# A selective scan on eight cores: the gate's product moves from VectorE to GpSimd, and the step sizes' running sums come one pair later

### Which function is being tuned?

```python
h = concat([s4d_kernel(...), txt], axis=1)                  # (4, 640, 1024)
# mixer, D = 2048 channels, N = 16 states, applied to layernorm(h)
u, gate = split(x @ W_in.T, 2)                              # two times 2048 channels
u = silu(conv(u) + conv_b)
dt, Bm, Cm = split(u @ Wx.T, [64, 80]); each through rmsnorm
delta = softplus(dt @ Wdt.T + dt_bias)
state = exp(delta * A) * state + (delta * u) * Bm           # one step per token
y = sum over n of state * Cm + u * D_param
y = y * silu(gate)                                          # silu(g) = g * sigmoid(g)
h = h + y @ W_out.T
h = h + low_rank_experts(layernorm(h))                      # top 16 of 64
```

### Which lines change?

ScalarE first copies g from PSUM into `s_gate`, ahead of the three activations. GpSimd multiplies that copy by the sigmoid, in place, ahead of the third drive product of the next chunk (`GATE_BEHIND = 4`, state 4), where VectorE did it behind the chunk's last pair. TensorE's next use of the bank waits for the copy and the first activation instead of the gate's product. `SPANS_AT` goes from state 8 to state 10: VectorE forms the next chunk's step sizes and running sums behind the sixth scan of a chunk, not the fifth.

```diff
-        SPANS_AT, GATE_AT = 8, N - 1
+        SPANS_AT, GATE_AT, GATE_BEHIND = 10, N - 1, 4
...
             def gate_sigmoid(part, c):
                 if part == 0:
                     act.wait_ge(g_mm, c + 1)
+                    need(act, y_ok, c)
+                    act.copy(s_gate[:], g_ps).then_inc(g_cp, 1)
+                elif part == 1:
                     need(act, g_used, c)
                     act.activation(g_sig, g_ps, ACT.Exp, scale=-1.0).then_inc(g_act, 1)
-                elif part == 1:
+                elif part == 2:
...
                     if n == GATE_AT - 2:
-                        for part in range(3):
+                        for part in range(4):
                             gate_sigmoid(part, c)
...
+            def gate(c):
+                pool.wait_ge(g_cp, c + 1)
+                pool.wait_ge(g_act, 3 * (c + 1))
+                pool.tensor_tensor(s_gate[:], s_gate[:], g_sig, ALU.mult).then_inc(g_used, 1)
...
+                    if n == GATE_BEHIND and c:
+                        gate(c - 1)
...
+            gate(DC - 1)
...
-            def gate(c):
-                dve.wait_ge(g_act, 3 * (c + 1))
-                need(dve, y_ok, c)
-                dve.tensor_tensor(s_gate[:], g_ps, g_sig, ALU.mult).then_inc(g_used, 1)
...
-                    if n == N - PAIR:
-                        gate(c)
...
                 if half == FULL_SLOTS:
                     need(pe, wdt_ld[c % 2], DMA * (c // 2))
-                    need(pe, g_used, c - 1)
+                    need(pe, g_cp, c - 1)
+                    need(pe, g_act, 3 * (c - 2) + 1)
                     need(pe, dl_cp, 2 * c)
```

More of the change, by code:

```diff
@@ L771, in scan_part @@
         dl_act = {half: sem(f"dl_act_{half}") for half in (FULL_SLOTS, WARM_SLOTS)}
-        names = ("sc_set dl_mm dl_cp dl_add r_ok du_ok wexp_ok fexp_ok drive_ok warm_ok scan_ok prod_ok sum_ok g_mm g_act g_used "
+        names = ("sc_set dl_mm dl_cp dl_add r_ok du_ok wexp_ok fexp_ok drive_ok warm_ok scan_ok prod_ok sum_ok g_mm g_cp g_act g_used "
                  "diag_ok y_ok unit_mm unit_cp").split()
-        (sc_set, dl_mm, dl_cp, dl_add, r_ok, du_ok, wexp_ok, fexp_ok, drive_ok, warm_ok, scan_ok, prod_ok, sum_ok, g_mm, g_act, g_used,
+        (sc_set, dl_mm, dl_cp, dl_add, r_ok, du_ok, wexp_ok, fexp_ok, drive_ok, warm_ok, scan_ok, prod_ok, sum_ok, g_mm, g_cp, g_act, g_used,
          diag_ok, y_ok, unit_mm, unit_cp) = (sem(x) for x in names)
```

### What did one profiled run look like?

How to read it: one execution, slowest core, us unless ns; L and a number is a source line. 1 busy time by engine, 2 the same in 40 slices (tenths; PEclk the granted TensorE clock), 3 DMA queues, 4 the chain that set the end, 5 groups by cost and what they waited for, 6 DMA issues and landing times. The chain is left out here.

```text
span 704.8 us, 8511 instructions; the slowest of 8 cores (695.1 to 704.8 us)
## 1 busy us (share of the span) xinstructions
PE 600.4 (85%) x2306; PEld 336.0 (48%) x2306; DVE 612.2 (87%) x1190; ACT 417.1 (59%) x1011; POOL 414.2 (59%) x190
## 2 busy tenths in 40 slices
PE   5979999999866687687598898898888679998997
PEld 5824444478643354343344444454454345454543
DVE  4999898749837999999999999999999999996722
ACT  2560113225337678777878888888888788761210
POOL 0180000021509989979879989989989989861100
PEclk9989999999986869988989999999999999999999
DMA  8131233147735006100000110200103200004401
GB/s 250 51 122 60 75 102 93 60 149 203 195 77 140 33 0 233 40 1 32 33 1 32 31 63 30 76 19 32 33 0 106 107 4 27 1 0 123 165 31 45
DMA packets 25624, 50.66 MB, mean 72 GB/s; under 512 B 5136, under 2 KB 13608, under 8 KB 25192
## 3 DMA queue, kind: packets, MB, share of 16 engines
q1 hardware_dynamic: 24712, 47.02, 21.8%
q10 hardware_dynamic: 864, 3.10, 1.5%
HBM read 48.18 MB, written 1.92 MB: 71 GB/s over the span
## 5 line engine op out<-in xcount | busy, mean ns | idle before, releaser
L988 POOL TENSOR_TENSOR drive<-du,raw_bc 128x1280 f32<-128x1280 f32 (+1 forms) x97 | 263.3, 2730 | 32.6 <-DVE pair L1026 21.0
L1026 DVE TENSOR_TENSOR_SCAN pair<-pair,drive 128x642 f32<-128x642 f32 x96 | 144.0, 1500 | 0.4 <-issue 0.4
L1156 PE MATMUL y_ps<-s4T,ident 128*128 128x320 f32 x256 | 91.1, 482 | 44.0 <-DVE s4T L1032 43.9
L900 ACT ACTIVATE pair<-span,a_par 128x320 f32<-128x320 f32 x256 | 124.9, 518 | 0.0
L638 PE MATMUL u_ps<-xnT,w_place 128*128 128x512 f32 (+1 forms) x352 | 114.6, 485 | 7.7 <-ACT raw_bc L299 5.2
L1156 PE MATMUL y_ps<-prod,ident 128*128 128x320 f32 x256 | 89.5, 475 | 21.4 <-DVE prod L1032 21.4
L891 ACT ACTIVATE warm_decay<-span,a_par 128x320 f32<-128x320 f32 x128 | 66.8, 522 | 44.9 <-DVE warm_decay L1020 44.9
L1156 PEld LDWEIGHTS y_ps<-s4T,ident 128*128 128x128 f32 x256 | 49.0, 205 | 90.0 <-DVE s4T L1032 70.9
L1098 PE MATMUL dt_ps<-xnT,w_g_sb 128*128 128x320 f32 x256 | 88.1, 455 | 0.0
L638 PEld LDWEIGHTS u_ps<-xnT,w_place 128*128 128x128 f32 x352 | 57.6, 193 | 61.8 <-issue 52.0
L988 POOL TENSOR_TENSOR w_place<-du,raw_bc 128x1280 f32<-128x1280 f32 x32 | 78.4, 2450 | 4.1 <-DVE pair L1026 3.7
(11 more groups left out here) (254 smaller groups left out, 889.5 us busy)
## 6 DMA issues: line engine op xcount, KB each, us to landing
w_place<-in_w_u SPq DMA_DIRECT2D x31, 512.0 KB, 4.0
w_g_sb<-in_w_g SPq DMA_DIRECT2D x16, 512.0 KB, 3.5
w_place<-in_w_out SPq DMA_DIRECT2D x4, 1280.0 KB, 9.6
w_place<-in_w_out SPq DMA_DIRECT2D x3, 1024.0 KB, 7.4
w_place<-in_rows ACTq DMA_DIRECT2D x4, 512.0 KB, 8.4
w_a_sb<-in_w_a SPq DMA_DIRECT2D x1, 2048.0 KB, 12.1
w_b_sb<-in_w_b SPq DMA_DIRECT2D x1, 2048.0 KB, 15.2
raw_bc<-bc_scr SPq DMA_DIRECT2D x8, 186.0 KB, 7.6
```

What stands on the lines that cost most here:

```text
L900: act.activation(by_state(p)[:, x, 1:], span[:, c % 2, step], ACT.Exp, scale=a_par[:, k:k + 1]).then_inc(fexp_ok, 1)
L988: pool.tensor_tensor(to, steps_u, rows, ALU.mult).then_inc(drive_ok, many)
L1026: dve.tensor_tensor_scan(states[p % 2], states[p % 2], drive[p % RING_U][:, 1], 0.0, ALU.mult, ALU.add).then_inc(scan_ok, 1)
L1156: mm = pe.matmul(y_ps, ident[:], prod[p % RING_C][:, x], start=False, stop=(n == N - 1 and x == PAIR - 1))
```

### How fast was the old version?

| quantity | value |
|---|---|
| time, median of 3 runs | 707.47 us (704.07 to 715.28) |
| profiled execution, its own time | 706.55 us |
| its span (core 2, the slowest; cores 695.1 to 704.8) | 704.8 us |
| busy: PE / DVE / ACT / POOL | 600.4 / 612.2 / 417.1 / 414.2 us |
| DVE busy in 400 to 450 us | 49.93 of 50 us |
| ACT and POOL busy in 400 to 450 us | 41.98 and 44.96 of 50 us |
| granted TensorE clock, 300 to 350 us and 400 to 450 us | 0.89 and 1.00 |
| scans of two neighbouring pairs start at | 425.37 and 428.30 us |
| `spans` of two neighbouring chunks start at | 419.31 and 445.19 us |

### Faster or slower?

Change in run time: +1.7%.

The changed kernel took 718.1 us (median of 4 runs, 717.55 to 718.86) against 707.12 us before (median of 4 runs, 704.07 to 715.28): a ratio of 1.0171, 95% interval 1.0136 to 1.0205. The ratio is of the means of the fast runs, without the one of 715.28 us, which fell in a slower state that some runs of any kernel here show. The kernel is slower by 1.7%, and its 718.1 us lie outside the predicted range of 702 to 715 us.

The account below looks back on a forecast made before the run. VectorE was taken to bound the scan: minus 6.4 us for the gate, plus 16 times 0.45 us of waits for GpSimd, about plus 1, gave 708 us, 8 times in 10 between 702 and 715.

Parts of the forecast that it names:

- VectorE bounds the scan, a chunk takes 25.88 us: Scan around 430 us: VectorE's instructions follow without a gap, 2.93 us a pair of states and 25.88 us a chunk.
- VectorE saves 0.40 us a chunk by the gate: Between a chunk's end and the next scan: the gate's 0.40 us leaves VectorE, worth at most 6.4 us over 16 chunks.
- VectorE waits 0.4 to 0.5 us a chunk for GpSimd: First and third drive products of a chunk: ready 0.2 us and about 0.4 us too late, counted as 16 times 0.45.
- The gate was ready: GpSimd's gate product in the next chunk: ready about 0.7 us before VectorE needs it.
- Together about plus 1 us: Whole scan: minus 6.4 for the gate, plus 16 times 0.45 for waits, about plus 1 us.
- ScalarE has room for the copy: ScalarE around the gate: the extra copy of 0.45 us fits its idle time, its wait for the step-size matmul shortens.
- The slower rival, a gate of 2.11 us on GpSimd: GpSimd's gate costs 2.11 us, VectorE waits about 1.6 us a chunk, about 725 us; slower by over 2%: chance 0.04.

### Why was the prediction wrong?

The main cause: **moving the step sizes' running sums one pair later makes TensorE's granted clock fall earlier and for longer in the chunks where TensorE has little to do, and the halved clock delays what the others wait for.** With the later sums alone, and the gate left on VectorE, the kernel took 722.66 us (ratio 1.0214); with the gate's move alone it took 706.39 us (0.9987). With three useless matmuls a chunk in TensorE's pauses of the first five chunks, and all of the change kept, the five early stretches of the scan (each from one forming of the sums to the next) went from 140.9 back to 130.1 us, TensorE's time at half clock in them from 64.0 us to none, and the time from 718.1 to 706.6 us. In the kernel before that half-clock time was 31.1 us, with the later sums alone it was 64.9 us, with the gate's move alone 28.2 us.

Point by point:

- *VectorE bounds the scan, a chunk takes 25.88 us.* True where the rows were read, around 430 us, at full clock. **This is the step that failed: one chunk at full clock stood for all sixteen.** The kernel before already had a clock of 0.89 between 300 and 350 us, and core 2's chunks there took 27.3 us. The sum had no term for the clock, and its longest side, 715 us, left none.
- *VectorE saves 0.40 us a chunk by the gate.* True at full clock: 26.42 us a chunk with the sums late and the gate on VectorE, 26.01 with the gate on GpSimd too. Where TensorE is at half clock more than that is given back: between 229 and 641 us VectorE on core 2 waited 7.2 us for the state sums ahead of `finish` and 6.6 us for decay factors, against 4.7 and 2.0 us before.
- *VectorE waits 0.4 to 0.5 us a chunk for GpSimd.* True in size: 0.43 us. It is one wait, for the first drive product, and not two small ones, since GpSimd's gate took 0.86 us and not 1.0 and the first wait has already put the third product's reader back. The gate was ready 1.7 us before VectorE read it, where 0.7 was forecast.
- *Together about plus 1 us.* The chunk at full clock around 430 us grew from 25.88 to 26.01 us, over 16 chunks plus 2 us. So the terms that were written down were off by about 1 us of the 11.
- *What was missing.* Of the 11.4 us by which the scan grew on the mean of the cores, 5.7 lie in five early stretches (135.2 to 140.9 us). The clock's part of these is larger, since with the useless matmuls added to either kernel they take 131.5 us in the one before and 130.1 in the changed one: the clock costs 3.7 us there before and 10.8 after, and the change saves 1.4 us otherwise, above all because one add of the step sizes per core no longer takes 2.87 us beside a drive product of GpSimd, but 0.81. Behind the five stretches 2.1 us lie in one chunk, around 450 us, that went from 25.9 to 28.1, and 2.2 in the last two stretches (52.4 to 54.6); the other 1.4 us are spread over six stretches at full clock.
- *The constant's other use.* The chunk at 450 us has a cause of its own in the diff, which the prediction passed over: the constant `SPANS_AT` also sets the start of the second group of output products, now at state 144 and not 142, so that TensorE's work was missing in the thin end of a chunk. With that start alone put back the chunk took 26.0 us on every core and the scan 1.9 us less; the kernel took 716.19 us, with a ratio whose interval overlaps that of the full change.
- *ScalarE has room for the copy.* True at full clock; no wait for it shows in the rows around 430 us. At half clock much of the loss went through ScalarE: in core 2's longest chunk it waited 2.34 and 3.32 us for step-size matmuls, and VectorE 2.52 us for its decay factors; in a half-clock chunk of the kernel before these waits were 2.34, 1.18 and 0.42 us.
- *The slower rival, a gate of 2.11 us on GpSimd.* Not so; it took 0.86 us.

How the clock falls is read in TensorE's rows. It pauses 2.10 us while VectorE forms the sums. Before, gate matmuls came behind that pause. Now it is followed by a state sum of 1.34 us, a pause of 1.59 us and a state sum that takes 2.5 us already, one pair earlier than before. The Trainium skill, "TensorE: Matmul & The Clock Gate", section "What's actually happening", has the clock of TensorE set by how busy it has been of late, at 2.4 or 1.2 GHz; these rows agree, with 1.34 and 2.50 us for the same work at 1.00 and 0.50 granted.

That it is the place of the pause was tested by moving TensorE's gate matmuls two states later in the changed kernel, so that two of them lie behind the pause again. TensorE's time at half clock in the five stretches went from 64.0 to 37.5 us. The kernel took 730.3 us all the same, since ScalarE then waited 24.7 us for these matmuls, so this run shows what the place does to the clock and not what it does to the time. VectorE's new 0.43 us wait does not bring the falls: they come 3.1 to 5.9 us after the sums begin, and the state sum that the wait delays comes 9.25 us after (238.54 against 229.29 us). At full clock the wait left the chunks at 26.0 us.

What stays open: whether the wait lengthens a low stretch that has begun, what makes the 2.2 us in the last two stretches (the clock is lower there too, 0.82 against 0.93 in the first of them on core 2), and where the part of the 11.5 us won back by the useless matmuls lies that is not in the scan (it got 8.4 us shorter).

### What carries over to other kernels?

Before a chunk's cost is multiplied by the number of chunks, read length and granted clock chunk by chunk: the one in which everything is full may be the exception. A pause of TensorE can cost time though VectorE is the busiest engine: where a change moves one, ask what TensorE does right before and behind it, and whether several thin stretches now touch. And search the code for every use of a constant that a diff changes, since a schedule may hang on it.

### What did the runs show of the hardware that was not expected?

- Useless matmuls made the kernel faster. With three of 512 columns in each of the first five chunks the changed kernel took 11.5 us less (718.1 to 706.6) and the kernel before 5 us less (707.1 to 702.0; ratio 0.9932, interval 0.9906 to 0.9958).
- The clock fell although no pause of TensorE was over 2.10 us ahead of the first half-clock sum in core 2's rows (228.80 to 235.07 us of the changed kernel); two pauses, of 2.10 and 1.59 us, with a state sum of 1.34 us between, preceded it.
- A VectorE operation with both inputs in SBUF was held up by GpSimd. With the gate's move alone, VectorE's add of the two parts of the step sizes took 1.57 us at 418.77 us, where it takes 0.81, while a drive product ran from 417.21 to 419.65; in the kernel before it took 2.87 us at 230.41 us, beside a product from 230.13 to 232.59. It counts as busy all that time. About half of the 6.4 us that the gate's move should have brought went there: on the mean of the cores its extra length came to 5.2 us over the scan with the gate moved alone and to 2.1 us before. The chunk with the 1.57 us took 26.25 us, one without any extra length 25.49. The Trainium skill, "SBUF — State Buffer", section "SBUF: two separate sides", states that such an operation and one of GpSimd that reads SBUF share a pair of ports, and that the first to start holds it for its whole instruction while the other is blocked; the trace agrees, with 0.76 us added, about what the drive product still had to run (0.88 us), and 2.06 us added for 2.18. In the full change the sums come late enough that GpSimd stands idle then, and the operation takes 0.81 us.
